# DMA issues moved from the sync queue to the scalar and GpSimd queues in a transformer layer on eight cores

### What does this kernel compute?

```python
def _L0_ffn_ref(x, w1_w, w1_s, w2_w, w2_s, h1_w, h1_s, h2_w, h2_s, w3_w, w3_s):
    h = jax.nn.silu(_tlin(x, w1_w, w1_s)) * _tlin(x, w2_w, w2_s)
    h = jax.nn.gelu(_tlin(h, h1_w, h1_s), approximate=False)
    h = jax.nn.gelu(_tlin(h, h2_w, h2_s), approximate=False)
    return _tlin(h, w3_w, w3_s)

x = x + _layernorm(_L0_attn_ref(_layernorm(x, axis=-1), ...), axis=-1)
x = x + _layernorm(_L0_ffn_ref(_layernorm(x, axis=-1), ...), axis=-1)
```

### What does the change do?

The issues of the weight loads (AB, hidden, O3) and of the xp reload before LN4 go from the sync queue to the scalar queue. The stores of the attention projection, xp, x2, the feed-forward output and y go from the sync queue to the GpSimd queue. The xp reload of the first two tiles of a chunk leaves `ln4_front` and becomes a call of `xpl_load` of its own. Transposing loads stay on sync. Sizes, waits, buffers and arithmetic are as before.

```diff
@@ a3_wo_m, a3_finish, ln2_finish: the stores
-                bb.sync(_st)
+                bb.gpsimd(_st)
...
-                bb.sync(_sp)
+                bb.gpsimd(_sp)
...
-                bb.sync(_w)
+                bb.gpsimd(_w)
@@ the weight loads: AB, _hid_pass, O3
-                    bb.sync(_wl)
+                    bb.scalar(_wl)
...
-                        bb.sync(_wl)
+                        bb.scalar(_wl)
...
-                    bb.sync(_wl)
+                    bb.scalar(_wl)
@@ ln4_front: without the xp reload
-                def ln4_front(jj, C=C, with_xpl=True):
+                def ln4_front(jj, C=C):
...
-                        if with_xpl:
-                            wait(sy, "cV", ev.get(f"ysb{j - 2}", 0))
-                            wait(sy, f"dXP{j % 4}", ev[f"xpw{j}"])
-                            ev[f"xpl{j}"] = inc(sy.dma_start(
-                                xpl[:, (jj % 2) * D:(jj % 2 + 1) * D],
-                                scr_xp[j * 128:(j + 1) * 128, :]), f"dXL{jj % 2}")
@@ xpl_load
-                    bb.sync(_l)
+                    bb.scalar(_l)
@@ ln4_finish: the store of y
-                    bb.sync(_o)
+                    bb.gpsimd(_o)
...
                 ln4_front(0)
+                xpl_load(0)
                 ln4_front(1)
+                xpl_load(1)
                 ln4_finish(0)
-                ln4_front(2, with_xpl=False)
+                ln4_front(2)
                 xpl_load(2)
                 ln4_finish(1)
-                ln4_front(3, with_xpl=False)
+                ln4_front(3)
                 xpl_load(3)
                 ln4_finish(2)
                 ln4_finish(3)
```

More of the change, by code:

```diff
@@ L1262, in build_core_program, with _l @@
                 ev["o3_done"] = cnt["cA"]
-                def ln4_front(jj, C=C, with_xpl=True):
+                def ln4_front(jj, C=C):
                     j = C * 4 + jj
                     slot = jj
-                    def _l(sy, j=j, slot=slot, jj=jj, C=C, with_xpl=with_xpl):
+                    def _l(sy, j=j, slot=slot, C=C):
                         wait(sy, "dFS", ev[f"scr_ff{C}"])
```

### Where does the old version spend its time?

The page is one execution under the profiler, slowest core; times in us unless marked ns, Lnnn a source line. Parts: engine busy times, 40 slices in busy tenths (PEclk is TensorE's granted clock), DMA queues, the critical chain, the costliest instruction groups (busy, mean ns, idle before and its releaser), DMA issues.

```text
span 6531.5 us, 39374 instructions; the slowest of 8 cores (6490.4 to 6531.5 us)
## 1 busy us (share of the span) xinstructions
PE 3263.9 (50%) x15168; PEld 1460.4 (22%) x15168; DVE 716.6 (11%) x1430; ACT 666.7 (10%) x928; POOL 98.2 (2%) x192
## 2 busy tenths in 40 slices
PE   0000255624443000000459984689946799669994
PEld 0000012212221000000124431234412344224441
DVE  0044101032211000000201001120001100020001
ACT  0000000122332000000112000121001110011000
POOL 0000000000000000000000000000000000000000
PEclk9999977855555555555779996899967899889996
DMA  9723444197987888654427544365534565355553
GB/s 126 143 92 97 92 72 73 39 125 184 111 131 174 139 176 148 190 162 101 116 77 188 140 123 104 82 165 150 145 84 100 130 166 146 95 131 145 139 142 90
DMA packets 1383255, 821.63 MB, mean 126 GB/s; under 512 B 607760, under 2 KB 1339040, under 8 KB 1368736
## 3 DMA queue, kind: packets, MB, share of 16 engines
q1 hardware_dynamic: 1362656, 625.12, 39.2%
q0 software_dynamic: 20416, 194.00, 17.3%
HBM read 627.12 MB, written 245.37 MB: 134 GB/s over the span
## 4 chain that ended last, share of the span: by engine, by line
PE 44%; DMA 29%; another core or an unknown queue 13%; SPq 6%; issue 3%; DVE 3%; ACT 1%; POOL 0%; DVEq 0%; ACTq 0%; POOLq 0%
PE ps_f L1175 27%; DMA p2b<-n_h 6%; DMA wbuf<-t_w 5%; DMA t_h<-p2b 4%; PE ps_f L1234 4%; PE ps_f L1109 4%; PE ps_f L1114 3%; DMA p2b<-n_w 3%; PE ps_cv L462 3%; DMA t_w<-p2b 2%; DMA lx<-x_full 2%; DMA cv_nat<-wconv 1%; SPq L450 1%; DMA wbuf<-t_h 1%
## 5 line engine op out<-in xcount | busy, mean ns | idle before, releaser
L1175 PE MATMUL ps_f<-cslab,wbuf 128*128 128x512 bf16 x4096 | 894.0, 382 | 44.5 <-DMA wbuf<-t_h 44.5
L1175 PE MATMUL ps_f<-hslab,wbuf 128*128 128x512 bf16 x4096 | 893.8, 382 | 44.3 <-DMA wbuf<-t_h 44.3
L462 PE MATMUL ps_cv<-xwin,wt_cv 128*128 128x512 bf16 (+1 forms) x576 | 183.8, 485 | 889.6 <-DMA wt_cv<-n_cv 889.6
L927 PE MATMUL ps_f<-ofm,wt_o 128*128 128x512 bf16 x256 | 61.9, 390 | 1047.1 <-DMA ofm<-scr_o 1046.4
L1175 PEld LDWEIGHTS ps_f<-cslab,wbuf 128*128 128x128 bf16 x4096 | 402.6, 98 | 535.9 <-issue 59.0
L1175 PEld LDWEIGHTS ps_f<-hslab,wbuf 128*128 128x128 bf16 x4096 | 402.7, 98 | 535.4 <-issue 58.2
L1109 PE MATMUL ps_f<-x2fm,wbuf 128*128 128x512 bf16 x1024 | 289.6, 434 | 457.0 <-DMA wbuf<-t_w 456.9
L1234 PE MATMUL ps_f<-hslab,wbuf 128*128 128x512 bf16 x1024 | 263.4, 426 | 206.9 <-DMA wbuf<-t_w 206.9
L462 PEld LDWEIGHTS ps_cv<-xwin,wt_cv 128*128 128x128 bf16 x576 | 60.0, 105 | 1013.0 <-issue 995.5
L927 PEld LDWEIGHTS ps_f<-ofm,wt_o 128*128 128x128 bf16 x256 | 25.4, 100 | 1079.4 <-issue 1051.3
L1114 PE MATMUL ps_f<-x2fm,wbuf 128*128 128x512 bf16 x1024 | 259.1, 399 | 0.0
(11 more groups left out here) (83 smaller groups left out, 1866.5 us busy)
## 6 DMA issues: line engine op xcount, KB each, us to landing
wbuf<-t_h SPq DMA_DIRECT2D x256, 1024.0 KB, 9.3
n_h<-h POOLq DMA_DIRECT2D x32, 2048.0 KB, 99.6
t_h<-p2b POOLq DMA_DIRECT2D x64, 1024.0 KB, 4.2
wbuf<-t_w SPq DMA_DIRECT2D x128, 512.0 KB, 5.4
wbuf<-t_w SPq DMA_DIRECT2D x32, 1024.0 KB, 7.9
n_w<-w POOLq DMA_DIRECT2D x16, 1024.0 KB, 164.6
lx<-x_full SPq DMA_DIRECT2D x32, 512.0 KB, 3.7
t_w<-p2b POOLq DMA_DIRECT2D x16, 1024.0 KB, 4.2
```

What stands on the lines that cost most here:

```text
L462: ins = t.matmul(ps_cv[ot][:, 0:pn], wt_cv_t(kd)[:, ot * 128:(ot + 1) * 128], xwin_t(kd)[:, w:3 * (pn - 1) + w + 1:3], start=(w == 0 and k ...
L927: ins = t.matmul(ps_w[m % 2][:, 0:512], wt_o_t(kd)[:, m * 128:(m + 1) * 128], ofm_t(kd), start=(kd == 0), stop=(kd == DT - 1))
L1175: ins = t.matmul(pb[mt][:, 0:TC], wbuf_t(par, k)[:, mt * 128:(mt + 1) * 128], src_t(k), start=(k == 0), stop=(k == DHT - 1))
```

### How fast was the old version?

| | before |
|---|---|
| time, median of 2 runs | 6546.95 us (6525.95 to 6567.96) |
| the profiled execution | 6533.07 us, span 6531.5 us |
| PE busy | 3263.9 us, 50% |
| DVE, ACT, POOL busy | 11%, 10%, 2% |
| mean DMA rate | 126 GB/s |
| two hidden passes of one chunk (line 1175) | 468 to 471 us |
| AB of one chunk | 208 to 211 us; 122 us in the last chunk |
| O3 of one chunk (line 1234) | 111 to 112 us from the first matmul to the last |
| stretch from O3 to the next AB | 59 us |

### Faster or slower?

Change in run time: +28.2%.

The changed kernel takes 8403.3 us (median of 11 runs, 8382.2 to 8449.3); the ratio to the kernel before is 1.282, 95% interval 1.277 to 1.287. It is slower by 28%. The predicted 8540 us was 137 us too high; the range held the time.

The account below looks back on a forecast made before the run. It took TensorE to bound the hidden passes, with loads hidden until the change makes them serial. 6547 + 1670 + 135 + 216 - 45 = 8523 us, with first loads about 8540 us, range 8350 to 8720 us.

Parts of the forecast that it names:

- 27.9 us for a block: Hidden passes: evictions 1.4, issue 0.4, load 9.3, start 0.4 and matmuls 16.4 us follow one another, 13.9 us more than 14.0.
- two evictions 1.4: Hidden block: two activations on ScalarE count in full, 1.4 us, between the block's matmuls and the next load's issue.
- The clock term: Hidden block: 64 matmuls take 16.4 us instead of 14.0, since the clock starts low after the idle stretch.
- the predicted 1670: Hidden passes: 15 blocks in each of 8 passes, 120 x 13.9 us, add 1,670 us.
- 351 forecast: AB, all chunks: weight loads turned serial add 135 us in the last chunk and 216 us in the others.
- 135 were forecast: AB, last chunk: a block goes from 7.6 to 16.6 us, 15 x 9.0 = 135 us more.
- the 72 of eight blocks at 9.0: AB, each of the other three chunks: eight blocks turn serial at 9.0 us each, together 216 us.
- the half which was serial already stays as it is: AB, the other three chunks: half the blocks are serial before the change, so only the other half adds time.
- 45 forecast: Around LN4: the sync queue loses y stores and reloads, about 15 us in each of three gaps, -45 us.
- none was forecast: O3: its loads are already held back by the ff_sb store, so the stage stays as it is.
- the 17 us for their first loads: Hidden passes: the first loads of a pass now stand behind evictions, raising the sum from 8523 to about 8540 us.
- The strongest rival: ScalarE's queue issues loads a block ahead, so serial O3 and AB blocks overlap: near 6100 us; chance of faster 0.02.

### Why was the prediction right, and where its terms were off?

**The cause.** The weight buffer has two halves, so that the load of one block can run under the matmuls of the one before. On the sync queue it did. The change put each load into ScalarE's in-order queue behind the eviction of the block before, and that eviction waits for all matmuls of its block. So every load is issued after the matmuls that it was to run under. The prediction said this, and the runs show it from both sides: with the loads alone put back on the sync queue the kernel took 6036 us instead of 8403; with the loads left on the scalar queue but issued ahead of the eviction it took about 6100 us; with the loads alone moved to the scalar queue, and the stores and reloads left where they were, it took 8419 us; and with everything on the sync queue, but each load made to wait for the block before, it took 8318 us.

**One hidden block: mechanism right, size 1.2 us too high.** The prediction gave 27.9 us for a block, 13.9 more than the 14.0 us of before; in the last chunk a block with its wait measured 26.7 us from start to start, 12.7 more. The term that failed is "two evictions 1.4": only a short piece of them lies on the chain. The profile has the load's issue 0.10 us after the first activation started, before that activation (0.69 us) was over and before the second had begun. What remains, on average, is 0.2 to reach the issue, 0.4 for it, 9.6 for the load, 0.25 to start and 16.2 for the matmuls. Over four chunks this term asked for about 135 us too many.

**The clock term held.** 64 matmuls took 13.9 us at a granted clock of 0.97 before and 16.2 us in the passes with an idle stretch ahead of each block; the prediction had 14.0 and 16.4, taken from the stage that was serial already. In the changed kernel the granted clock of one block, after 10.55 us without a matmul, ran like this (windows, core 6: length; busy time of PE, PEld, DVE, ACT, POOL; clock; DMA share; GB/s):

```profile
7797.05:7807.60 10.55, 0.00 (x0) 0.02 (x1) 0.00 (x0) 1.27 (x2) 0.00 (x0) 0.71 0.78 199
7807.60:7812.00 4.40, 4.39 (x11) 1.54 (x12) 0.00 (x0) 0.00 (x0) 0.00 (x0) 0.52 0.00 0
7812.00:7816.00 4.00, 4.00 (x20) 1.84 (x19) 0.00 (x0) 0.00 (x0) 0.00 (x0) 1.00 0.00 0
```

That is the lower level, 1.2 GHz, for about the first 4 us of matmuls, and 2.4 GHz after. About 2.3 of the 12.7 us that a block lost are this; the other 10.4 are the load and its issue.

**A term that was missing.** The prediction had nothing for the layernorm steps of the next chunk, which ScalarE does between blocks. They now stand before a load: in one such block the load was issued 3.04 us after the eviction started, not 0.10 us. A change of the activation table, 1.28 us, is about as long there as the two evictions (1.27 us). Eight blocks of a chunk are held so, 31 us in all, and the passes of the three chunks with these steps took 36, 25 and 36 us more than those of the chunk without. Hence the hidden passes lost 1635 us in all, close to the predicted 1670, but by luck: the size of a block was too high, a term was missing, and the two misses nearly cancel. The Trainium skill, page "ScalarE: Activation LUTs", section "What ACT_TABLE_LOAD costs", gives about 1283 ns for such a load, and this trace agrees (1.28 us). It adds about 1.4 us for a drain at every switch. This trace shows none: in the block told above the table load starts 0.02 us after the evictions end and the layernorm's first activation 0.01 us after the table load, and the measurement decides.

**AB: 250 us lost, 351 forecast.** In the last chunk AB took 240.1 us instead of 115.0: 125 us, where 135 were forecast. A serial block took 15.4 us there from start to start, not 16.6, since the eviction is hardly on the chain here too and the matmuls took 9.0 us (144.15/16), not 9.4; a block before took 7.2 us, not 7.6. In each of the other chunks AB lost 45, 44 and 36 us, not the 72 of eight blocks at 9.0. The step that was wrong there is that the half which was serial already stays as it is. Up to the start of the eighth block a chunk did lose 52 to 54 us, but the blocks from there on became shorter: from 18.5 to 19.1 us each before to 17.0 to 17.5 us. Before, such a block's load stood behind a store of the attention projection, which waits for its eviction to end; now it has only that eviction's wait ahead of it, and is issued 2.0 us after the last AB matmul.

**The stretches from O3 to the next AB: 39 us gained, 45 forecast.** Before, the sync queue had stores of y and reloads of xp ahead of the transposing loads. The three stretches fell from 176 to 137 us; no run tells how much each moved store or reload makes of it. O3 itself gained 9 us, where none was forecast.

**The sum.** The range held the time because the main mechanism was right. Of the 137 us that the forecast was too high, AB makes about 100 us and the hidden passes, with the 17 us for their first loads, about 50; the other stretches together take back about 15.

**The other side.** The strongest rival said that ScalarE's queue might in fact issue the loads a block ahead, for a time near 6100 us. The condition did not hold, but its price was right: once the loads do run ahead and the stores are off their queue, on the sync or on the scalar queue, the kernel takes 6036 or about 6100 us, 8.6% and 7.5% below the kernel before. What held the loads of O3 and of half of AB in the kernel before were stores on the same queue, each waiting for an eviction: with the stores and the xp reloads moved and the loads on sync, AB of one chunk fell from 215 to 140 us and O3 from 109 to 57 us.

**Which queue issues makes hardly a difference to a load.** In the serial hidden blocks of the last chunk it was 9.9 us on average from the issue on the scalar queue to the first matmul, and 9.7 us from the issue on the sync queue; the 64 matmuls took 16.2 us both times. The Trainium skill, page "DMA: Bandwidth & Descriptors", section "Issuing engines are not separate DMA queues", says that DMAs started by any engine run on the same 16 DMA engines, and that issuing from several saves only the time to start them. For the load itself the trace agrees. For the kernel the saving was larger than the issue time: what counted was which waits stood ahead of the load in its queue.

### What carries over to other kernels?

Before a load is moved to a compute engine's queue, read what stands ahead of it there: if that instruction waits for the block which the load is meant to run under, the second buffer is worth nothing, however free the engine is (ScalarE was busy for 8% of the span here). Issue a prefetch ahead of the eviction in program order, or keep loads on a queue where nothing waits for the current block. And take stores off the loads' queue: a store that waits for an eviction holds back every load behind it, and moving only the stores and the xp reloads off the sync queue took the kernel to 0.914 of its time.

### What did the runs show of the hardware that was not expected?

- ScalarE's queue starts a DMA issue while activations ahead of it in program order are still running or have not begun: with two activations of 0.69 us ahead, the issue began 0.10 us after the start of the first and 0.49 us before the start of the second. Activations cost a load behind them what they wait for, not their own length. The layernorm's pair of activations, where the second waits for the result of the first, did hold the load, to 0.07 us after the second had started.
- Of the two DMAs of a hidden weight block (1 MB each) the first takes 0.37 us to issue on the scalar queue, the second 1.6 us in the median and from 0.9 to 5.7 us in the changed kernel, up to 7.3 us in the one that issues a block ahead. The sync queue of the kernel before shows the same: 0.36 and 1.7 us in the median. On the scalar queue the long issue did not hold the block's second activation, which stands ahead of it in program order: it started 0.09 us into the issue.
